# One snap in place of an allocated register for a running total

### Which function is being tuned?

```python
h = jnp.maximum(_layernorm(x, axis=-1), 0.0)
x = x + _L0_gnn_ref(h, src, dst, ...)      # edge softmax per dst, sum of Wh[src], GRU cell
h = jnp.maximum(_layernorm(x, axis=-1), 0.0)
x = x + _L1_gnn_ref(h, edge_index, edge_attr_4, ...)

# in _L1_gnn_ref
etypes = jnp.argmax(edge_feat, axis=1)
for _ in range(N_STEPS):                    # 4
    trans = jnp.einsum('nd,tod->tno', h, W_edge) + b_edge[:, None, :]
    msg = trans[etypes, src]
    a = jax.ops.segment_sum(msg, dst, num_segments=N)
    h = _gru_cell(a, h, W_ih, W_hh, b_ih, b_hh)
```

### Which lines change?

The running total is returned by one `snap` of the sum. Before, the sum was moved into a register allocated for it, and that register was snapped with stated bounds. It acts on both engines, for each of the 20 windows.

```diff
         def edge_tiles(eng, j, ahead):
             word = eng.value_load(table[0:1, j:j + 1], min_val=0, max_val=65536 * (ETP + 1))
             first, second, tiles = eng.snap(word & 255), eng.snap((word >> 8) & 255), eng.snap(word >> 16)
-            total = eng.alloc_register()
-            eng.reg_mov(total, ahead + 2 * tiles)
-            return (first, second, tiles, ahead), eng.snap(total, min_val=0, max_val=4 * NS * ETP)
+            return (first, second, tiles, ahead), eng.snap(ahead + 2 * tiles)
```

### Where does the old version spend its time?

How to read it: one execution, slowest core, us unless ns; L and a number is a source line. 1 busy time by engine, 2 the same in 40 slices (tenths; PEclk the granted TensorE clock), 3 DMA queues, 4 the chain that set the end, 5 groups by cost and what they waited for, 6 DMA issues and landing times.

```text
span 499.1 us, 9268 instructions
## 1 busy us (share of the span) xinstructions
PE 423.2 (85%) x3176; PEld 352.2 (71%) x3176; DVE 289.0 (58%) x746; ACT 173.6 (35%) x310; POOL 12.0 (2%) x33
## 2 busy tenths in 40 slices
PE   1387686787877895868979999999999999999994
PEld 0374354477767794755758788887888878888894
DVE  6979788998898874456523644235342444433322
ACT  3620334566666666343302322023220231202111
POOL 2101000000000000101000000000000000000000
PEclk9879987899899899899989999999999999999998
DMA  6000000000000000000000000000000000000001
GB/s 164 22 0 1 1 1 1 1 1 2 1 2 2 2 2 1 0 0 1 3 5 1 0 1 2 1 0 1 1 1 0 1 2 1 1 1 1 1 21 32
DMA packets 5834, 3.56 MB, mean 7 GB/s; under 512 B 495, under 2 KB 5632, under 8 KB 5788
## 3 DMA queue, kind: packets, MB, share of 16 engines
q1 hardware_dynamic: 4516, 2.42, 1.9%
q10 hardware_dynamic: 1272, 0.54, 0.4%
HBM read 2.31 MB, written 0.64 MB: 6 GB/s over the span
## 4 chain that ended last, share of the span: by engine, by line
PE 66%; DVE 17%; issue 6%; ACT 5%; DVEq 4%; DMA 0%; POOL 0%; SPq 0%; ACTq 0%; POOLq 0%
PE small L1430 34%; PE big L1418 7%; DVE cell_hot L839 5%; PE small L1303 4%; PE big L1286 4%; DVE absent L860 3%; DVE absent L856 3%; DVEq L839 2%; PE big L1381 1%; PE big L1383 1%; PE big L1382 1%; PE big L1372 1%; PE big L1374 1%; PE big L1373 1%; ACT absent L457 1%
## 5 line engine op out<-in xcount | busy, mean ns | idle before, releaser
L1430 PE MATMUL small<-nibbles,store 128*128 128x256 fp8e4 (+1 forms) x1600 | 176.1, 271 | 2.8 <-issue 2.8
L1430 PEld LDWEIGHTS small<-nibbles,store 128*128 128x128 f16 x1600 | 156.4, 98 | 24.3 <-issue 8.2
L839 DVE TENSOR_SCALAR cell_hot<-iota,cell_w,fields 128x320 bf16<-128x320 f16 x264 | 74.9, 358 | 13.9 <-issue 8.8
L1286 PE MATMUL big<-cell_hot,store 128*128 128x320 bf16 x264 | 57.5, 346 | 25.5 <-DVE cell_hot L839 18.7
L1286 PEld LDWEIGHTS big<-cell_hot,store 128*128 x264 | 35.5, 145 | 42.7 <-issue 37.9
L1087 DVE TENSOR_SCALAR aS<-small,edge_down 128x256 f32<-128x256 f32 (+1 forms) x20 | 9.6, 478 | 94.1 <-PE small L1430 94.1
L606 ACT CAST store<-digit_words 128x512 f16<-128x512 f32 x40 | 24.6, 619 | 105.3 <-DVE digit_words L1000 105.3
L1000 DVE TENSOR_TENSOR digit_words<-big,edge_rows 128x512 f32<-128x512 f32 x40 | 27.2, 689 | 27.4 <-PE big L1418 27.4
L1418 PE MATMUL big<-wT,h 128*128 128x512 f32 x80 | 38.1, 597 | 2.3 <-ACT h L602 2.3
L943 DVE SCALAR_TENSOR_TENSOR cell_hot<-rz,cell_hot 128x256 f32<-128x256 f32 (+1 forms) x25 | 10.5, 419 | 35.9 <-ACT cell_hot L577 35.9
L1303 PE MATMUL small<-ident,nibbles 128*128 128x128 f16 x400 | 29.1, 243 | 0.8 <-DVE nibbles L849 0.2
(11 more groups left out here) (241 smaller groups left out, 515.1 us busy)
## 6 DMA issues: line engine op xcount, KB each, us to landing
xn<-in_x SPq DMA_DIRECT2D x1, 576.0 KB
out<-xn SPq DMA_DIRECT2D x4, 128.0 KB
store<-in_edge_attr SPq DMA_DIRECT2D x1, 256.0 KB
wn<-in_L_gnn_W_edge SPq DMA_DIRECT2D x1, 256.0 KB, 6.4
wn<-in_L_gnn_Wi ACTq DMA_DIRECT2D x1, 192.0 KB, 3.9
wn<-in_L_gnn_Wh_g ACTq DMA_DIRECT2D x1, 192.0 KB, 6.1
wn<-in_L_gnn_W_ih SPq DMA_DIRECT2D x1, 192.0 KB, 6.2
wn<-in_L_gnn_W_hh SPq DMA_DIRECT2D x1, 192.0 KB, 6.2
```

The costliest lines, as they stand in the source:

```text
L839: last = v.tensor_scalar(half_hot[:, b * GROUP + q], iota[:, b * HALF:(b + 1) * HALF], cell_w[:, half, bass.ds(tile + q, 1)], fields[:, 1, ...
L1286: last = mm(big[:, 2 * half + b, 0:HALF], lane_hot[:, :, bass.ds(tile + q, 1)].rearrange("p l a -> p (l a)"), half_hot[:, b * GROUP + q], ...
L1430: last = mm((psA, psD)[g % 2][:, 0:w], m16[s % 2][:, i, part, t * P:(t + 1) * P], A8[:, t % 2, i, c * CH:c * CH + w, t // 2], start=(i == ...
```

### What were the times without the change?

| | us |
|---|---|
| time before, median of 3 (500.78 to 501.7) | 500.92 |
| the profiled execution's own time | 500.92 |
| its span | 499.1 |
| VectorE busy, 60 to 105 us | 39.99 of 45 |
| TensorE busy, 60 to 105 us | 32.90 of 45 |
| VectorE busy, 105 to 150 us | 39.44 of 45 |
| one-hots on VectorE (L839), all 264 | 74.9, idle before them 13.9, 8.8 of it at issue |

### Did it help?

The edit cost 1.2% of the run time.

The changed kernel is slower: 506.31 us (504.78 to 509.06) against 501.31 us (500.78 to 502.65) for the kernel before in the same comparison, a ratio of 1.0122 with a 95% interval of 1.0079 to 1.0166. The executions of the changed kernel lie further apart than those of the kernel before; the profiled one took 507.11 us. Of the changed kernel 21 executions are on record in all: eleven lie between 504.69 and 507.38 us, ten between 508.89 and 510.15 us, and their median is 507.38 us. So a median of four can fall on either side by some 2 us. The forecast was 499.8 us, with a range up to 501.4 us.

A forecast was written before the change was run, and what follows sets the result against it. The prediction took VectorE's one-hots to bound the window stage, with TensorE mostly waiting. 0.9 us from three turns plus 0.2 us from the others made 1.1 us off 500.92: 499.8 us, range 498.3 to 501.4 us.

The forecast's parts named there:

- What bounds the kernel there: Window stage, about 20 to 178 us: TensorE mostly waits for VectorE's one-hots, so its shorter register operation gives nothing.
- The operation of 0.192 us on VectorE: Fused register operation ahead of 19 of 20 windows; becoming plain or joined to a neighbour saves about 0.145 us a window.
- Gaps of 0.48 us ahead of a one-hot: VectorE idles where two table reads outlast its multiplication; 0.29 us won in each of three turns makes 0.9 us.
- such waits: Other turns, gaps about 0.1 us: some wait for ScalarE's absences later, giving the gain back; 0.2 us allowed together.
- The strongest way to the other side: Loop wait values carry the whole sum: 0.05 us more in each of 33 VectorE rounds, 1.65 us, giving 502.6 us.
- 0.14 for slower: Chance of a slower kernel, beside 0.46 for faster by over 0.2% and 0.40 for within 0.2%.
- The reversal: The way to a slower kernel: longer fused operations in VectorE's loop, 1.65 us more, 502.6 us.

### Why was the prediction wrong?

The main cause of the measured 5.0 us (506.31 against 501.31) is on TensorE, in the window stage, where counts are built window by window from VectorE's one-hots. A sum that is only snapped, and is used inside a loop only, is added up anew in every round of the loop from the counts of all windows before it: 83 fused register operations of 0.204 us (median), none before. They stand ahead of the first matmul of a round. What earlier queued matmuls don't cover of them holds it back; in the last window TensorE idles 1.24 us and its eight matmuls take 1.75 us in place of 1.29. With the new form on TensorE alone the kernel took 509.9 us against 501.27, with it on VectorE alone 502.23. With one wait added that uses the total ahead of the loop, the 83 operations became 19 outside of it and the kernel took 502.68 us.

Point by point:

- **What bounds the kernel there: VectorE's one-hots, with TensorE mostly waiting for them.** Right on average, wrong where it mattered. This is the step that failed: as TensorE mostly waits for one-hots (18.7 us in all), the prediction put the change of its register work at nothing, and took it to be a shorter operation. What came was up to eight fused operations in a round. In the second window of each late turn (a turn is two windows) the one-hots are ready: before, the eight matmuls started 0.05 us after the window's zeroing matmuls began and ran in 1.29 us. In the changed kernel they started 0.29 us after them in window 9, then later with every turn, up to 1.44 us in window 19, and ran in 1.75 to 1.80 us. Part of it came back in the window that follows, where TensorE then waited less for one-hots.
- **The operation of 0.192 us on VectorE becomes a plain one or joins a neighbour.** It did vanish, on both engines, but the addition was not dropped: VectorE has 18 operations of 0.156 us (median) at another line in its place, and 33 fused operations at the end of its rounds where plain ones of 0.040 us stood. Summed over the window stage its register work stayed about the same, 46.3 us before and 46.9 us after. With the new form on VectorE alone the kernel took 1.0 us more, not 1.1 us less.
- **Gaps of 0.48 us ahead of a one-hot give 0.29 us each.** The mechanism was right, and mis-sized on the low side: the turn looked at went from 0.48 to 0.15 us, and all idle time of this kind ahead of one-hots from 8.8 to 6.6 us, in the changed kernel as with the new form on VectorE alone, where 1.1 us was forecast. It brought nothing to the end of the stage. With VectorE's form alone the stage without its count turns (TensorE's transposes of the counts) was 123.6 us against 123.1, and VectorE's wait for ScalarE's `absent`, a tile of the attention, grew from 5.2 to 8.4 us. The prediction had such waits give back a part only. In that execution the count turns were also 2.0 us longer, so how much the waits owe to the change stays open.
- **The strongest way to the other side: the value is no longer fixed in a register, so each loop's wait values carry the whole sum.** This is what happened, but the loss came on the other engine and was several times larger. It was priced at 0.05 us in each of 33 rounds on VectorE, 1.65 us. There the operations of the loop line did grow by 1.6 us (from 5.5 to 7.1 us), while others went away, and the kernel with that form alone took 1.0 us more. On TensorE it was up to eight operations of 0.204 us in a round, 83 in all, and the window stage without its count turns grew by 6.6 us, from 123.1 to 129.7 us in the two traces. VectorE has no such growing sums: its wait ahead of `cell_w` (the window's cell numbers), which uses the total, stands outside of the loops.
- **The range, 498.3 to 501.4 us, and 0.14 for slower.** Both rested on a compiled form that no row of before could show. The reversal was priced from one short operation a round, though a full sum can span 19 windows.

How much of the cost lies where: with the sum cut off from window 9 on, 20 operations in the early windows were left and the kernel took 504.9 us. With the sum restarted after window 9 it took 507.11 us, which by the time isn't told apart from the changed kernel; in its trace 38 operations are left and the stage without count turns is 126.8 us, between the 123.6 us of VectorE's form alone and the 129.7 us of the changed kernel. Some 1 us of the loss belongs to VectorE's form (502.23 against 501.27).

With every third total in a register on TensorE no such operation stood in its loops, and the kernel still took 507.38 us. There the stage without count turns was back at 123.6 us, and the loss came later: TensorE's jump into the message steps took 6.31 us of idle time in place of 3.02.

What stays open: why the executions of the changed kernel lie in two groups, 504.7 to 507.4 us and 508.9 to 510.2 us. With TensorE's new form alone the four executions lie in or close to the same groups (506.52, and 509.49 to 510.65 us), so that its median is higher (509.9 us against 506.31) need not be an effect of the kernel. Only one execution of each kernel was traced.

### What carries over to other kernels?

A running total that is read inside a loop has to be formed outside of it: move it into an allocated register, or use it once ahead of the loop, and look in the instruction list for what stands behind the loop's head. A shorter source line says nothing of the instructions. An engine that waits most of its time still has places where its work is ready and only its sequencer is late; find those before calling its register work free.

### What did the runs show of the hardware?

- Register operations of TensorE's sequencer are paid by the engine as soon as no earlier work covers them: four fused operations in the last window's round left a pause of about 0.04 us behind 2.45 us of queued aggregation, eight left 1.24 us. The eight matmuls took 1.29 us when their register work ran during the aggregation and 1.75 to 1.79 us when it did not.
- The jump of TensorE over the general path costs 2.76 to 3.22 us of idle time in seven traces and 6.31 us in one whose code ahead of it is shorter; that kernel took 507.38 us though its window stage without count turns was within 0.5 us of the kernel before. In its trace 3.5 us of the pause stand between two neighbouring register operations that are 0.1 us apart in the seven others, and within them one 16 KB packet of the instruction queue q8 moves (0.96 us); that queue has 29 packets there and 28 in the seven others. So a block of instructions fetched late is the likely cause of the extra pause; no kernel changed that place alone. The Trainium skill ("Advanced Engine Details and Errata", "ISA Cache") says that instructions are cached in lines of 16 KB, 256 instructions each, that there are only two, and gives 32 KB for the whole, 128 KB on TensorE. The page of before agrees with the size of a line in queue q8, whose 28 packets are 0.46 MB, 16 KB each; its other instruction queue, q14, moved 18 packets and 0.15 MB. How many lines TensorE holds is shown by no run here.
- Behind this pause the granted clock can be at its lower level (1.2 GHz of 2.4). After the 6.31 us of idle time the sixteen matmuls ran at a granted clock of 0.50 and took 3.59 us. After the shorter pauses it varies: in five traces they ran at 1.00 and took 1.92 us, in the kernel before (pause of 2.76 us) at 0.66 and took 2.75 us, and with TensorE's new form alone (pause of 2.80 us) at 0.73 and took 2.51 us.
